# Identity products in TensorE's waits, a moved split of context weights and another order of fp8 inputs, at the entry to a head attention

## The chip, the cores and the metric

One Trainium2 chip, 8 cores, one launch. Each core computes 2 of the 16 sequences and never speaks to another. The metric is the device time in microseconds (us) of the slowest core.

## The reference

A decoder layer with three blocks over x of 16 x 128 x 256, each followed by a residual sum and a layer norm without weights:

```python
x = _layernorm(x + attn(x))              # 32 query heads of 8, 8 key heads, rotary, softmax
x = _layernorm(x + xattn(x, ctx_2048))   # the head attention, below
x = _layernorm(x + ffn(x))               # top 4 of 32 experts, and the chunked experts
```

The middle block takes a layer norm with weights, rounds it to fp8 with four different input scales (q, qx, k, v) and multiplies by fp8 weights; context keys and values come from ctx in f32:

```python
ln_out = _ln(hidden_states, ln_w, ln_b)
q  = _ln(_fp8_linear_pertensor(ln_out, wq, ...), qln_w, qln_b)     # 16 heads of 128
k  = _ln(_fp8_linear_pertensor(ln_out, wk, ...), kln_w, kln_b)     # 8 groups
v  = _fp8_linear_pertensor(ln_out, wv, ...)
qx = _ln(_fp8_linear_pertensor(ln_out, wqx, ...), qxln_w, qxln_b)
kx, vx = split(cond @ w_kv_x.T); kx = _ln(kx, kxln_w, kxln_b)
cat = concat([gqa(q, k, v), gqa(qx, kx, vx)])
return fp8(cat / proj_smooth) @ wproj.T * (proj_in_scale * proj_w_scale)
```

## The kernel before, in words

Stage A is the first attention, stage L the layer norms and the fp8 rounding between, stage B the head attention, stage C the experts. Each engine runs its own program, written out by hand in `build` (L95 to L148); semaphores order them. Where f32 precision is wanted on the faster fp32r products, a matrix is split into a high part (ScalarE copies it to fp32r) and a low part (VectorE or GpSimd subtracts the high part), and TensorE adds the products of both.

**Stage L.** For each of the 2 batches b: VectorE takes moments, GpSimd the root (L159 to L167, `root`), VectorE applies the norm; twice, the second time into z (L719). TensorE turns z (L724), ScalarE applies the layer norm's weights (L731), VectorE rounds for all four kinds at once (L742 to L752, `rounds`, the fp8 rounding by adding and subtracting a magic number). ScalarE makes the high parts x_h kind by kind (L735, `highs`), VectorE the low parts x_l (L754, `lows`); after each kind a semaphore is raised, in the order q, qx, k, v.

**Stage B** goes over 4 pairs of groups, 2 batches and 2 sides (s = 0 self, s = 1 context): 16 halves h in the order of pair, batch, side; two halves are a unit. For a half: `project_q` (q or qx) and `project_kv` (k and v, or the context's kx and vx) on TensorE (L1084, L1085; L1102 to L1104), moments on VectorE (L969, L973), roots on GpSimd (L837 to L844), norms on ScalarE (L901, L907), only for half 0 the norm of k on VectorE (L980), turns of q and k on TensorE (L1112, L1120), copies with weights on ScalarE (L919, L922), scores (L1130), maxima on VectorE (L987), exponentials on ScalarE (L929), reciprocal sums on VectorE (L992), weights on GpSimd (L851), turns of the probabilities (L1139), the weighted sum (L1146), output product (L1156).

A half's products wait for x_l by count: `product` waits until the semaphore has passed the kind's number. The context products of pair gp wait until 2 (gp + 1) halves of context weights are split.

**Context weights.** Of each pair, two halves c. SP loads them into wc_raw (two buffers, L685); ScalarE makes the high part (L894), GpSimd the low part (L832, `split_low`). The loads of pairs 2 and 3 wait on SP's queue until 2 and 4 low parts are done; behind them on the same queue stand the router's gate (L1269) and the experts' tiles (L1273), the first eight of which wait for nothing but the end of stage A.

**Order around the change.** GpSimd: roots of batch 0, both low parts of pair 0 (`first_low`), roots of batch 1, loads of pair 1's projection weights (L809, L812, issued by GpSimd), roots of half 0, both low parts of pair 1 (L856, L857), roots of half 1, then the loop over H with the low parts of pairs 2 and 3 in fixed places (`lows_at`). VectorE: z of batch 0, the end of stage A mixed in, rounding and low parts of batch 0 around the norms of batch 1, moments of half 0, rounding of batch 1, norm of k, moments of half 1, maxima of half 0, low parts of batch 1. TensorE: the last turns and products of stage A, half 0's projections, turn of z of batch 1, half 1's projections, turns of half 0, scores of half 0, projections of half 2.

Identity products are there already in stage A: four products of the identity with itself ahead of a score (L484), whose result nobody reads.

Of the kernel before, what the change touches and what calls it, by code (L numbers as in the profile page):

```python
# [67 lines left out]
def build(nc, a, ctx):  # L68

    def sem(name):
        return ctx.enter_context(nc.semaphore(name))

    def place(stack, side):
        return lambda name, shape, dt: stack.enter_context(nc.sbuf_tensor("sb_" + name, shape, dt, side=side))

    banks = [ctx.enter_context(nc.psum_tensor(f"bank{i}", [P, 512], F32)) for i in range(8)]
    sb = place(ctx, "left")  # L80
    xres = sb("xres", [P, NB, D], F32)
    stats = sb("stats", [P, NB, 6], F32)
    ident = sb("ident", [P, P], F32)
    norm = Norm(sb, sem)

    with ExitStack() as right:
        with ExitStack() as left:
            A = stage_a(nc, a, sem, left, banks, xres, stats, ident)
            early = early_buffers(place(right, "right"))
        L = stage_l(nc, a, sem, banks, xres, stats, ident, norm, early)  # L90
        B = stage_b(nc, a, sem, sb, banks, xres, ident, early, A.done)
        late = late_buffers(sb)
    C = stage_c(nc, a, sem, place(ctx, "right"), banks, xres, stats, ident, norm, late, A.done, B)

    with nc.Block() as block:  # L95

        @block.sync
        def _(sp):
            A.sync(sp)
            L.sync(sp)  # L100
            C.sync(sp)

        @block.gpsimd
        def _(pool):
            A.gpsimd(pool, L.split_context)
            L.set_up_more(pool)
            B.load_first(pool)
            L.gpsimd(pool, 0)
            B.first_low(pool)
            L.gpsimd(pool, 1)  # L110
            B.gpsimd(pool, C.load_sel)
            C.gpsimd(pool)

        @block.scalar
        def _(act):
            end_a = A.scalar(act, lambda act: B.split_pair(act, 0))
            L.affine(act, 0)
            end_a()
            L.highs(act, 0)
            L.affine(act, 1)  # L120
            B.split_pair(act, 1)
            B.scalar(act, lambda act: L.highs(act, 1), C.split_first)
            C.scalar(act)

        @block.vector
        def _(dve):
            end_a = A.vector(dve, L.set_up)
            norm.moments(dve, stats, 0)
            L.first_norm(dve, 0)
            L.second_norm(dve, 0)  # L130
            end_a(0)
            L.rounds(dve, 0)
            end_a(1)
            norm.moments(dve, stats, 1)
            L.lows(dve, 0, range(2))
            L.first_norm(dve, 1)
            L.lows(dve, 0, range(2, KINDS))
            L.second_norm(dve, 1)
            B.vector(dve, lambda dve: L.rounds(dve, 1), lambda dve: L.lows(dve, 1), lambda dve, part: C.enter(dve, 0, part))
            C.vector(dve)  # L140

        @block.tensor
        def _(pe):
            end_a = A.tensor(pe)
            L.tensor(pe, 0)
            end_a()
            B.tensor(pe, lambda pe: L.tensor(pe, 1), C.end_of_b)
            C.tensor(pe)  # L148
# [514 lines left out]
def stage_l(nc, a, sem, banks, xres, stats, ident, norm, e):  # L663
# [6 lines left out]
    c_high, c_low, set_up_done = sem("c_high"), sem("c_low"), sem("l_set_up")  # L670
    l_dve = sem("l_dve")
    bank_z = (banks[0], banks[7])
    constants = ((e.ln_wb, a["ln_wb"]), (e.in_scale, a["in_scale"]), (e.w_scale, a["w_scale"].to_broadcast([P, KINDS])),
                 (e.smooth, a["smooth"]), (e.norm_w, a["norm_w"]), (e.norm_b, a["norm_b"]),
                 (e.out_scale, a["out_scale"].to_broadcast([P, 2])))
# [58 lines left out]

    def highs(act, b):  # L735
        act.wait_ge(xq_ready, b + 1)
        for kind in range(KINDS):
            for c in range(KC):
                ins = act.activation(e.x_h[:, b, kind, c, :], e.xq[:, b, kind, c, :], ACT.Copy, scale=e.fold[:, kind, c:c + 1])
            ins.then_inc(x_high, 1)  # L740
# [10 lines left out]
        link(dve.tensor_tensor(flat(e.total[:]), flat(e.y[:]), flat(e.magic[:]), ALU.add))  # L751
        dve.tensor_tensor(flat(e.xq[:, b]), flat(e.total[:]), flat(e.magic[:]), ALU.subtract).then_inc(xq_ready, 1)  # L752

    def lows(dve, b, kinds=range(KINDS)):  # L754
        dve.wait_ge(xq_ready, b + 1)
        for kind in kinds:
            dve.wait_ge(x_high, KINDS * b + kind + 1)
            for c in range(KC):
                ins = dve.scalar_tensor_tensor(out=e.x_l[:, b, kind, c, :], in0=e.xq[:, b, kind, c, :], scalar=e.fold[:, kind, c:c + 1],  # L759
                                               in1=e.x_h[:, b, kind, c, :].bitcast(F32), op0=ALU.mult, op1=ALU.subtract)  # L760
            ins.then_inc(x_low, 1)

    e.wc_loaded, e.wc_split, e.c_low, e.x_low, e.set_up_done = wc_loaded, wc_split, c_low, x_low, set_up_done
    s = Stage()
    s.sync, s.split_context, s.set_up, s.gpsimd, s.tensor = sync, split_context, set_up, gpsimd, tensor
    s.set_up_more = set_up_more
# [4 lines left out]
def stage_b(nc, a, sem, sb, banks, xres, ident, e, a_done):  # L771
# [51 lines left out]


    highs_at = {4 * gp - 7 + c: (gp, c) for gp in range(2, PAIRS) for c in range(KC)}
    lows_at = {4 * gp - 6 + c: (gp, c) for gp in range(2, PAIRS) for c in range(KC)}
    loads_w8_at = {4 * gp - 6: gp for gp in range(2, PAIRS)}
    loads_wp_at = {4 * gp: gp for gp in range(2, PAIRS)}

# [4 lines left out]
    def gpsimd(pool, load_more):  # L834
        link = Chain(pool, b_pool, 1).link

        def roots(h):  # L837

            s = h % 2
            pool.wait_ge(var_ready, h + 1)  # L840
            pool.tensor_scalar(nmean[:, s], mv[:, s, :, 0], -1.0, None, ALU.mult)
            link(pool.tensor_scalar(nvar[:, s], mv[:, s, :, 1], EPS, None, ALU.add))
            link(pool.tensor_tensor(nrstd[:, s], nvar[:, s], e.minus_half[:], ALU.pow))  # L843
            pool.tensor_tensor(nbias[:, s], nmean[:, s], nrstd[:, s], ALU.mult).then_inc(rstd_ready, 1)  # L844

        def weights(h):
            s = h % 2
            pool.wait_ge(recip_ready, h + 1)
            for g in range(2):
                own = slice(g * XH, (g + 1) * XH)  # L850
                pool.tensor_tensor(probs[:, s, own], probs[:, s, own], ap_bcast(precip[:, s, own], 2, P), ALU.mult).then_inc(p_ready, 1)  # L851

        load_rest(pool)
        pool.wait_ge(b_pool, 1)
        roots(0)
        for c in range(KC):  # L856
            split_low(pool, 1, c)  # L857
        roots(1)
        for H in range(HALVES):
            if H == 1:  # L860
                roots(3)
            weights(H)
            if H == 0:
                roots(2)
            if H == 4:
                load_more(pool)
            if H in loads_w8_at:
                gp = loads_w8_at[H]
                pool.wait_ge(f_ready, 2 * 2 * NB * (gp - 1))
                load_w8(pool, gp)  # L870
            if H in loads_wp_at:
                gp = loads_wp_at[H]
                pool.wait_ge(y_ready, NB * (gp - 1))
                load_wp(pool, gp)
            if H >= 1 and H + 3 < HALVES:
                roots(H + 3)
            if H in lows_at:
                split_low(pool, *lows_at[H])
# [193 lines left out]
    def tensor(pe, meanwhile, at_end):  # L1072
# [5 lines left out]
            product(bank_q[s][:], b, gp, s, ("q", "qx")[s], PH * XD).then_inc(f_ready, 1)  # L1078

        def product(out, b, gp, kind, name, width):  # L1080
            pe.wait_ge(e.x_low, KINDS * b + kind + 1)
            cols = slice(COLS[name], COLS[name] + width)
            for c in range(KC):
                pe.matmul(out, e.x_h[:, b, kind, c, :], w8[gp % 2][:, c, cols], start=(c == 0), stop=False)  # L1084
                mm = pe.matmul(out, e.x_l[:, b, kind, c, :], w8[gp % 2][:, c, cols], start=False, stop=(c == KC - 1))  # L1085
            return mm
# [55 lines left out]
        def weigh(h):  # L1142
# [4 lines left out]
                               pT[:, s, g * XH:(g + 1) * XH, :].rearrange("p h t -> p (h t)"), start=True, stop=True)  # L1147
            mm.then_inc(o_ready, 1)

        def out_product(U, halves=range(2)):  # L1150
            gp = U // NB
            pe.wait_ge(cat_ready, U + 1 + halves[0])
# [5 lines left out]
            if halves[-1] == 1:  # L1158
                mm.then_inc(y_ready, 1)

        project_q(0)
        project_kv(0)
        meanwhile(pe)
        project_q(1)
        project_kv(1)
        turn_q(0)
        turn_k(0)
        for H in range(HALVES - 2):
            scores(H)
            if H == 1:  # L1170
                project_q(3)
                project_kv(3)
            if H % 2 == 1 and H >= 5:
                out_product((H - 5) // 2)
            if H >= 1:
                weigh(H - 1)
            if H == 0:
                project_q(2)
                project_kv(2)
            turn_q(H + 1)  # L1180
            turn_k(H + 1)
            if H >= 1 and H + 3 < HALVES:
                project_q(H + 3)
                project_kv(H + 3)
            turn_p(H)
# [455 lines left out]
```

## Time and profile before

| | us |
|---|---|
| median of the runs shown (292.78 to 293.24, 3 runs) | 293.15 |
| the profiled execution's own time | 292.65 |
| its span on the slowest core, core 2 | 290.8 |
| span of the other cores | 289.0 to 290.6 |

The profile is of one execution; times in it count from the span's start on core 2, unless a row names another core. The busy time of an engine is the time in which it worked; "idle before" is how long it stood still before an instruction, and the name behind the arrow is the instruction that ended the wait. The granted clock is TensorE's, 1.00 for 2.4 GHz and 0.50 for 1.2 GHz. PE is TensorE, PEld its weight loads, DVE VectorE, ACT ScalarE, POOL GpSimd, SP the engine whose queue loads most tiles. A product in f32 of 128 columns shows as two instructions.

### The profile page before, as it was taken

Reading aid. Unit: us, or ns where it says so; the run is one execution under the profiler, and the core shown is the slowest. Engines: PE = TensorE matmul, PEld = TensorE weight load, DVE = VectorE, ACT = ScalarE, POOL = GpSimd, SP = SyncE. Lnnn points to the kernel's source line nnn. Section 1 sums busy time; section 2 is a strip of 40 time slices with the busy share of each in tenths; the row PEclk is TensorE's granted clock in tenths of the full one; section 3 lists DMA queues with packets and bytes.
Section 4 is the critical chain, followed back from the end, with each engine's and each line's share of the span. In section 5 each row is a group of like instructions: output and inputs, shape, how many; then the busy total and the mean of one; then the engine's idle time right before and its main releaser. Section 6 shows DMA issues by size and latency. Waiting matters only on the chain.

```text
span 290.8 us, 4948 instructions; the slowest of 8 cores (289.0 to 290.8 us)
## 1 busy us (share of the span) xinstructions
PE 239.9 (82%) x1560; PEld 204.7 (70%) x1560; DVE 190.7 (66%) x565; ACT 189.8 (65%) x535; POOL 164.0 (56%) x199
## 2 busy tenths in 40 slices
PE   3779986394788998999999566599898999999991
PEld 1356653173577777878787443498898999999991
DVE  1668776987655677787877687575545555555554
ACT  1289983436789989989889852076564665566620
POOL 3195004257355795786767321159864988888722
PEclk9989999668699999999999985569999999999998
DMA  4534800228960609324002101317735476551001
GB/s 107 126 143 112 181 0 0 72 108 215 264 217 0 219 0 349 125 106 75 0 0 43 31 1 55 110 51 179 199 117 164 123 200 169 173 167 42 0 2 36
DMA packets 11147, 31.13 MB, mean 107 GB/s; under 512 B 2545, under 2 KB 4338, under 8 KB 10482
## 3 DMA queue, kind: packets, MB, share of 16 engines
q1 hardware_dynamic: 9280, 19.53, 23.5%
q0 software_dynamic: 1296, 11.01, 13.5%
q10 hardware_dynamic: 546, 0.27, 0.3%
q8 instruction: 13, 0.21, 0.3%
q14 instruction: 12, 0.10, 0.1%
HBM read 32.65 MB, written 0.26 MB: 113 GB/s over the span
## 4 chain that ended last, share of the span: by engine, by line
PE 51%; ACT 19%; DVE 17%; POOL 6%; issue 4%; DMA 1%; POOLq 0%; ACTq 0%; DVEq 0%
PE bank L1505 7%; PE bank L1506 7%; PE bank L1507 7%; ACT sb_probs L266 4%; PE bank L1146 3%; ACT sb_normed L901 3%; PE bank L1522 3%; PE bank L1524 3%; PE bank L1523 3%; PE bank L1084 3%; ACT sb_b_probs L929 2%; PE bank L1085 2%; PE bank L1514 2%; PE bank L1156 2%; ACT sb_normed L907 2%
## 5 line engine op out<-in xcount | busy, mean ns | idle before, releaser
L1299 POOL TENSOR_TENSOR sb_e_wl<-sb_e_raw,sb_e_wh 128x768 fp32r<-128x768 f32 x37 | 69.0, 1872 | 24.4 <-ACT sb_e_wh L1315 24.4
L1505 PE MATMUL bank<-sb_x_h,sb_e_wh 128*128 128x256 f32 x160 | 46.0, 288 | 0.0
L1506 PE MATMUL bank<-sb_x_h,sb_e_wl 128*128 128x256 f32 x160 | 45.8, 286 | 0.0
L1507 PE MATMUL bank<-sb_x_l,sb_e_wh 128*128 128x256 f32 x160 | 45.7, 286 | 0.0
L1353 ACT ACTIVATE sb_e_hid_h<-bank 128x256 fp32r<-128x256 f32 x40 | 15.4, 385 | 33.3 <-DVE bank L1447 31.1
L1315 ACT ACTIVATE sb_e_wh<-sb_e_raw 128x768 fp32r<-128x768 f32 x40 | 33.7, 844 | 0.0
L1505 PEld LDWEIGHTS bank<-sb_x_h,sb_e_wh 128*128 128x128 f32 x160 | 31.3, 196 | 0.0
L1506 PEld LDWEIGHTS bank<-sb_x_h,sb_e_wl 128*128 128x128 f32 x160 | 31.2, 195 | 0.0
L1507 PEld LDWEIGHTS bank<-sb_x_l,sb_e_wh 128*128 128x128 f32 x160 | 31.2, 195 | 0.0
L851 POOL TENSOR_TENSOR sb_b_probs<-sb_b_probs,sb_b_precip 128x256 f32<-128x256 f32 x32 | 19.8, 639 | 19.3 <-DVE sb_b_precip L992 19.3
L1449 DVE TENSOR_TENSOR sb_e_hid_l<-bank,sb_e_hid_h 128x256 fp32r<-128x256 f32 x40 | 17.0, 425 | 19.5 <-ACT sb_e_hid_h L1353 19.5
L1084 PE MATMUL bank<-sb_w,sb_xq_h 128*128 128x512 f32 (+1 forms) x64 | 24.9, 401 | 5.4 <-DVE sb_xq_l L759 5.4
L969 DVE BATCH_NORM_STATS2 sb_b_st<-bank 128x6 f32<-128x128 f32 x96 | 22.0, 285 | 10.8 <-PE bank L1085 7.5
L165 POOL TENSOR_SCALAR sb_ln_veps<-sb_ln_mv 128x1 f32<-128x1 f32 x8 | 3.1, 384 | 44.7 <-DVE sb_ln_mv L170 44.6
L929 ACT ACTIVATE sb_b_probs<-bank,sb_b_negmax 128x128 f32<-128x128 f32 x64 | 23.0, 393 | 8.0 <-DVE sb_b_negmax L987 8.0
L901 ACT ACTIVATE sb_normed<-bank,sb_b_nbias,sb_b_nrstd 128x128 f32<-128x128 f32 x64 | 24.2, 476 | 4.3 <-POOL sb_b_nbias L844 4.3
L1447 DVE TENSOR_TENSOR bank<-sb_e_gated,bank 128x256 f32<-128x256 f32 x40 | 17.1, 428 | 11.5 <-PE bank L1514 11.5
L843 POOL TENSOR_TENSOR sb_b_nrstd<-sb_b_nvar,sb_b_minus_half 128x6 f32<-128x6 f32 x16 | 22.9, 1430 | 1.3
L1522 PE MATMUL bank<-sb_e_wh,sb_e_hid_h 128*128 128x256 f32 x80 | 22.8, 285 | 0.8 <-DVE sb_e_hid_l L1449 0.8
L1396 DVE TENSOR_TENSOR sb_e_gated<-sb_e_sg,bank 128x256 f32<-128x256 f32 x40 | 16.9, 422 | 9.5 <-PE bank L1507 6.8
L1146 PE MATMUL bank<-sb_b_pT,sb_vv 128*128 128x256 f32 x64 | 18.3, 411 | 5.6 <-ACT sb_b_pT L935 5.5
L1085 PE MATMUL bank<-sb_w,sb_xq_l 128*128 128x512 f32 (+1 forms) x64 | 22.7, 372 | 0.0
(196 smaller groups left out, 674.5 us busy)
## 6 DMA issues: line engine op xcount, KB each, us to landing
sb_e_raw<-w_tiles SPq DMA_DIRECT2D x40, 384.0 KB, 3.5
sb_w<-w_pairs POOLq DMA_DIRECT2D x4, 1536.0 KB, 8.8
sb_sel<-sel POOLq DMA_DIRECT2D x1, 2560.0 KB, 11.3
sb_wc_raw<-wc_pairs SPq DMA_DIRECT2D x4, 512.0 KB, 5.3
sb_wp<-wproj_pairs POOLq DMA_DIRECT2D x4, 512.0 KB, 8.8
sb_xT<-xT SPq DMA_DIRECT2D x1, 256.0 KB, 4.1
sb_w_o<-w_oT SPq DMA_DIRECT2D x1, 256.0 KB, 3.1
sb_xres<-x SPq DMA_DIRECT2D x1, 256.0 KB, 4.7
```

The source lines that it names most:

```text
L843: link(pool.tensor_tensor(nrstd[:, s], nvar[:, s], e.minus_half[:], ALU.pow))
L901: ins = act.activation(normed[:, s, i, :], bank_q[s][:, i * XD:(i + 1) * XD], ACT.Identity, bias=nbias[:, s, i:i + 1], scale=nrstd[:, s, i ...
L929: ins = act.activation(probs[:, s, i, :], bank_s[s][:, i * P:(i + 1) * P], ACT.Exp, bias=negmax[:, s, i:i + 1], accum_out=psum_[:, s, i:i ...
L1084: pe.matmul(out, e.x_h[:, b, kind, c, :], w8[gp % 2][:, c, cols], start=(c == 0), stop=False)
L1085: mm = pe.matmul(out, e.x_l[:, b, kind, c, :], w8[gp % 2][:, c, cols], start=False, stop=(c == KC - 1))
L1146: mm = pe.matmul(bank_s[s][:, g * XH * P:(g + 1) * XH * P], vv[h % 3][:, g, :], pT[:, s, g * XH:(g + 1) * XH, :].rearrange("p h t -> p (h ...
L1299: pool.tensor_tensor(w_l[k][:], e.raw[t % RAWS][:], w_h[k][:].bitcast(F32), ALU.subtract).then_inc(w_ready, 1)
L1315: act.activation(w_h[k][:], e.raw[t % RAWS][:], ACT.Copy).then_inc(w_high, 1)
L1505: pe.matmul(bank[:, 0:NT], w_h[k][:, col], e.x_h[:, c, :], start=(c == 0), stop=False)
L1506: pe.matmul(bank[:, 0:NT], w_l[k][:, col], e.x_h[:, c, :], start=False, stop=False)
L1507: mm = pe.matmul(bank[:, 0:NT], w_h[k][:, col], e.x_l[:, c, :], start=False, stop=(c == KC - 1))
L1522: pe.matmul(out, hid_h[p][:, own(b)], wd_h, start=(t == 0), stop=False)
```

## The change

Four edits:

- TensorE multiplies the identity by itself in four places of stage B's beginning: 9 times before half 0's projections, 10 times after half 1's projections (both into the bank T_KO), 3 times before the scores of half 0 and 7 times before the projections of half 2 (both into a bank of scores). No wait stands ahead of them; nobody reads the results.
- GpSimd splits pair 0's low parts after the roots of batch 1, not before.
- GpSimd splits pair 1's low parts in the loop, at H = 0 and H = 1 (at the end of the turn, like those of later pairs), not between the roots of halves 0 and 1.
- The fp8 inputs' high and low parts are made in the order q, k, v, qx.

```diff
             L.gpsimd(pool, 0)
+            L.gpsimd(pool, 1)
             B.first_low(pool)
-            L.gpsimd(pool, 1)
             B.gpsimd(pool, C.load_sel)
...
+    USED = (0, 2, 3, 1)
...
-        for kind in range(KINDS):
+        for kind in USED:
             for c in range(KC):
                 ins = act.activation(e.x_h[:, b, kind, c, :], ...
...
-        for kind in kinds:
-            dve.wait_ge(x_high, KINDS * b + kind + 1)
+        for turn in turns:
+            kind = USED[turn]
+            dve.wait_ge(x_high, KINDS * b + turn + 1)
...
+    e.x_turn = {kind: turn for turn, kind in enumerate(USED)}
...
-    lows_at = {4 * gp - 6 + c: (gp, c) for gp in range(2, PAIRS) for c in range(KC)}
+    lows_at = {max(4 * gp - 6, 0) + c: (gp, c) for gp in range(1, PAIRS) for c in range(KC)}
...
         roots(0)
-        for c in range(KC):
-            split_low(pool, 1, c)
         roots(1)
...
-            pe.wait_ge(e.x_low, KINDS * b + kind + 1)
+            pe.wait_ge(e.x_low, KINDS * b + e.x_turn[kind] + 1)
...
+        def keep_busy(bank, times):
+
+            for _ in range(times):
+                pe.matmul(bank[:, 0:P], ident[:], ident[:], start=True, stop=True)
...
+        keep_busy(T_KO, 9)
         project_q(0)
         project_kv(0)
         meanwhile(pe)
         project_q(1)
         project_kv(1)
+        keep_busy(T_KO, 10)
         turn_q(0)
         turn_k(0)
+        keep_busy(bank_s[1], 3)
         for H in range(HALVES - 2):
             scores(H)
...
             if H == 0:
+                keep_busy(bank_s[1], 7)
                 project_q(2)
                 project_kv(2)
```

## Rows read from the trace of the kernel before

**Rows 1.** The head of the profile's page.

```profile
span 290.8 us, 4948 instructions; the slowest of 8 cores (289.0 to 290.8 us)
```

**Rows 2.** Windows, core 2: length, busy us of each engine, clock, DMA share, GB/s.

```profile
53.57:63.81 10.24, 6.22 (x20) 4.65 (x19) 9.24 (x33) 3.67 (x12) 3.16 (x8) 0.50 0.15 54
65.47:70.64 5.17, 1.10 (x6) 0.62 (x6) 5.03 (x14) 2.80 (x7) 4.25 (x4) 1.00 1.00 246
70.64:77.46 6.82, 5.16 (x18) 4.51 (x19) 4.18 (x20) 6.25 (x24) 3.27 (x6) 0.50 0.85 210
84.00:100.00 16.00, 14.35 (x90) 12.42 (x90) 8.77 (x40) 15.99 (x54) 11.38 (x20) 1.00 0.29 99
158.40:165.20 6.80, 4.61 (x30) 3.48 (x29) 4.16 (x9) 6.74 (x25) 1.97 (x4) 1.00 0.37 70
186.69:193.52 6.83, 6.70 (x31) 6.73 (x32) 3.99 (x18) 4.34 (x10) 1.39 (x1) 0.50 0.23 60
```

**Rows 3.** Timeline of TensorE: start, length, line, operation, shapes, [idle before, releaser].

```profile
49.96 0.47 PE L554 MATMUL bank<-sb_ident,sb_oT 72*128 72x72 f32 x4 [0.68 <-ACT sb_oT L280]
...
58.02 0.77 PE L1084 MATMUL bank<-sb_w,sb_xq_h 128*128 128x512 f32 x1 [4.01 <-DVE sb_xq_l L759]
...
63.94 0.39 PE L1102 MATMUL bank<-sb_wc_h,sb_c_h 128*128 128x512 f32 x1
...
68.49 0.66 PE L1112 MATMUL bank<-sb_ident,sb_normed 128*128 128x128 f32 x4 [3.03 <-ACT sb_normed L901]
...
70.91 2.08 PE L1130 MATMUL bank<-sb_kTb,sb_qTb 128*128 128x128 f32 x8 [1.10 <-ACT sb_kTb L922]
74.38 0.76 PE L1084 MATMUL bank<-sb_w,sb_xq_h 128*128 128x512 f32 x1 [1.40 <-DVE sb_xq_l L759]
...
77.73 0.60 PE L1112 MATMUL bank<-sb_ident,sb_normed 128*128 128x128 f32 x4
...
85.66 0.48 PE L1084 MATMUL bank<-sb_w,sb_xq_h 128*128 128x512 f32 x1
...
87.63 0.60 PE L1139 MATMUL bank<-sb_ident,sb_b_probs 128*128 128x128 f32 x4
88.07 1.06 PE L1130 MATMUL bank<-sb_kTb,sb_qTb 128*128 128x128 f32 x8
```

**Rows 4.** Timeline of ScalarE.

```profile
66.93 1.51 ACT L901 ACTIVATE sb_normed<-bank,sb_b_nbias,sb_b_nrstd 128x128 f32<-128x128 f32 x4 [2.50 <-POOL sb_b_nbias L844]
...
81.37 1.51 ACT L901 ACTIVATE sb_normed<-bank,sb_b_nbias,sb_b_nrstd 128x128 f32<-128x128 f32 x4 [1.77 <-POOL sb_b_nbias L844]
...
86.85 0.63 ACT L894 ACTIVATE sb_wc_h<-sb_wc_raw 128x512 fp32r<-128x512 f32 x1
```

**Rows 5.** Timeline of VectorE.

```profile
49.48 1.35 DVE L174 TENSOR_SCALAR sb_z<-sb_xres,sb_ln_mv,sb_ln_rstd 128x256 f32<-128x256 f32 x1 [0.99 <-POOL sb_ln_rstd L167]
...
60.48 0.41 DVE L174 TENSOR_SCALAR sb_z<-sb_xres,sb_ln_mv,sb_ln_rstd 128x256 f32<-128x256 f32 x1
...
66.86 1.80 DVE L752 TENSOR_TENSOR sb_xq<-sb_l_total,sb_l_magic 128x1024 bf16<-128x1024 bf16 x1
```

**Rows 6.** Timeline of GpSimd.

```profile
49.42 2.53 POOL L832 TENSOR_TENSOR sb_wc_l<-sb_wc_raw,sb_wc_h 128x512 fp32r<-128x512 f32 x2
...
60.41 0.64 POOL L809 DMA_DIRECT2D sb_w<-w_pairs  x1
...
63.36 0.27 POOL L841 TENSOR_SCALAR sb_b_nmean<-sb_b_mv 128x6 f32<-128x6 f32 x1 [1.77 <-DVE sb_b_mv L973]
```

**Rows 7.** Stage A's identity line: count, duration min/median/max in ns, first and last start.

```profile
L484 PE MATMUL bank<-sb_ident x8: 273/275/275, 14.7 to 15.5; 128*128 128x128 f32 x8
```

**Rows 8.** Timeline of SP's queue.

```profile
51.98 18.17 SPq L685 DMA_DIRECT2D sb_wc_raw<-wc_pairs  x2
...
71.25 5.15 SPq L1273 DMA_DIRECT2D sb_e_raw<-w_tiles  x8
```

**Rows 9.** Windows of core 5, columns as in the windows of core 2.

```profile
190.85:193.00 2.15, 2.15 (x20) 2.15 (x20) 1.94 (x9) 1.68 (x4) 2.15 (x2) 1.00 0.00 0
```

More of the change, by code:

```diff
@@ L752, in rounds, with lows @@
         dve.tensor_tensor(flat(e.xq[:, b]), flat(e.total[:]), flat(e.magic[:]), ALU.subtract).then_inc(xq_ready, 1)
-    def lows(dve, b, kinds=range(KINDS)):
+    def lows(dve, b, turns=range(KINDS)):
         dve.wait_ge(xq_ready, b + 1)
-        for kind in kinds:
-            dve.wait_ge(x_high, KINDS * b + kind + 1)
+        for turn in turns:
+            kind = USED[turn]
+            dve.wait_ge(x_high, KINDS * b + turn + 1)
             for c in range(KC):
```

## The prediction

> **What bounds the kernel now.** I read the head of the page first: the profiled core takes 290.8 us [rows 1], and its own run 292.65 us, so 1.85 us lie around the span. The median of the runs shown, 293.15 us, is 0.5 us above that run; I sum against the 292.65 and add the 0.5 at the end. Then I read the page's line of the granted clock, and the windows view around its two dips [rows 2]. The reader is to see that TensorE stands at 0.50 (1.2 GHz) from 53.57 to 63.81, at full clock (2.4 GHz) for a short while, and at 0.50 again from 70.64 to 77.46. That is the entry to the head attention: stage A has ended, and unit 0 can't start before the layer norm, the fp8 rounding and the split of batch 0 are done. A second dip lies where the experts begin (186.69 to 193.52); nothing in the diff stands there.
>
> The chain of waits through the entry runs over three engines, so I read each engine's timeline. TensorE [rows 3] waits 4.01 us for the low part of q, 3.03 us for the normed q of unit half 0, 1.10 us for its keys and 1.40 us for batch 1's q. Between these it works at half clock: scores of half 0 take 2.08 us at 70.91 against 1.06 at 88.07; the q, k and v products of batch 1 run from 74.38 to 77.73, 3.35 us, against 1.97 for the same shapes from 85.66 to 87.63. ScalarE [rows 4] can't norm half 2 before 81.37, and from 84 to 100 it is busy 15.99 of 16.00 us [rows 2]. So the path is: entry until ScalarE begins half 2, from there ScalarE. What brings its 81.37 forward comes off the end; what doesn't is hidden.
>
> **The change, step by step.** *First split moved behind batch 1's roots.* GpSimd's split of pair 0 takes 2.53 us from 49.42 [rows 6]. The layer norm z of batch 0 on VectorE starts 0.06 later and takes 1.35 us, where batch 1's, beside no such work, takes 0.41 [rows 5]. Without the split z ends 0.94 earlier, at 49.9; TensorE, however, turns heads until 50.43 [rows 3] before it can turn z. Gain 50.83 - 50.43 = 0.4, and all of batch 0's rounding and splitting moves with it: q's first product from 58.02 to 57.6.
>
> *Nine identities.* The eight passes of the four identities in stage A start over 0.8 us [rows 7], 0.114 each, two to a product: 0.23 us at full clock, 0.46 at half. Nine take 2.1 or 4.1 us in a wait of 4.01. Even at half clock they cost nothing, or 0.1. What they buy is TensorE at work ahead of its real products. Whether the clock then stays up or comes back is not shown by any row; the ends are half clock as now and full clock from 57.6 on. I take full: in the row nearest to it, 158.40 to 165.20, TensorE works 4.61 of 6.80 us with pauses and the clock holds [rows 2].
>
> *Order of kinds.* k's and v's inputs come second and third instead of third and fourth. While the products were slow this hid; at full clock batch 0's products end at about 60.1: the last low part ends where z of batch 1 starts, 60.48 less 0.4 [rows 5], v's one kind (about half a us) before it, and v's products behind that.
>
> *z of batch 1.* The split now starts where batch 1's root ends, just as it did for batch 0, so I move the 1.35 us from one batch to the other: z of batch 1 ends at 61.4. Behind it on VectorE are the moments of half 0. They end where they do now, near 63.2; GpSimd waits for them until 63.36 today [rows 6]. So the 0.94 takes back the gain of 0.4 there. Between no collision and a full one I take the full one, by that row.
>
> *GpSimd's queue.* It now does the split, 60.0 to 62.5, then issues the two weight loads of pair 1, 0.64 us for the first [rows 6] and as much for the other, to 63.8, then the roots of half 0, which begin at 63.36 now. They end at 66.9 now [rows 4], stretched by VectorE's rounding beside them. New end between 66.9 and 67.6; taken 67.2, 0.3 later. The context product of half 1 needs the split: 62.5 is ahead of its 63.94. On the other side, pair 1's split (two halves) no longer stands behind those roots. The rounding's last step, 1.80 us at 66.86 [rows 5], stalls as z did; it loses about 0.9 of that, and the norm of k and the copy of v behind it no longer hold up ScalarE. Scores of half 0 then start between 70.2 and 70.9; I take 70.6, 0.3 earlier.
>
> *Ten and three identities.* At full clock the context product ends near 64.4, ten end at 66.7, inside the gap that ends at 68.5 or later; three take 0.7 in the wait of 1.10. Cost nothing; at half clock ten take 4.6 and stand in the way by 0.5. If the clock holds, the scores take 1.06 instead of 2.08: they end at 71.65 instead of 72.99.
>
> *Seven identities.* 1.6 us, to 73.3. The low part of batch 1's q, which ends at 74.3 now [rows 3], comes behind the scores' maxima, and so 1.3 earlier, at 73.0; the products start at 73.3 (the identities cost 0.3 here) and end at 75.4 instead of 77.73. **That is 2.3 us earlier**, and half 2's moments, roots and norm follow.
>
> *Pair 1's split moved to halves 0 and 1.* 1.25 us each on GpSimd. The first half lies behind the roots of half 2, where GpSimd waits anyway. The second stands ahead of the weights of half 2 and of the context product of half 5, which waits for it: between 0 and all of its 1.25. GpSimd is busy 11.38 us of the 16 from 84 to 100 [rows 2], so most of it falls into pauses; taken 0.3.
>
> *SP's queue.* Its load of pair 2 waits for the first split and starts at about 62.5, not 51.98 [rows 8]; it is used at 86.85 [rows 4]. The load of pair 3, the gate and the first eight expert tiles (71.25 now) wait for the last half of pair 1's split, near 90. The tiles serve the experts, at 187: no cost. For a while they meet the loads of pair 2's projection weights; 0 taken.
>
> **Sum:** -2.3 + 0.3 = -2.0; 292.65 - 2.0 + 0.5 = **291.15 us**. One bound more: on core 5 the clock is back at 190.85 [rows 9], on core 2 only at 193.52 [rows 2]. A program that arrives earlier may meet either. Half of those 2.7 us is 1.3; if core 5 is ahead by all of 1.8 [rows 1], half of the rest is 0.4. I take 0.7, up or down.
>
> **The rivals.** *The clock falls once more before the scores.* Now it falls at 70.64 with TensorE busy 1.10 of the 5.17 us before, all transposes [rows 2]. The three identities may be too few. Then scores take 2.08, the seven identities run at half clock until it returns, near 74 as TensorE no longer pauses; they end at 75.0, the products at 77.0. That is 0.75 earlier, less 0.3: 292.65 - 0.45 + 0.5 = 292.7, or 292.4 if the second split costs nothing. For it: the wait for ScalarE's norm is not removed, and ten identities end 2 us ahead of it. Against it: the clock held through the pauses of 158.40 to 165.20 [rows 2].
> The Trainium skill (TensorE: Matmul & The Clock Gate, Part 4: PE-mode transpose) says that transposes don't count as busy for the clock the way products do. By that rule this rival would be the outcome, since the turns of q and k just ahead of the scores would not help the three identities. No row here separates the two.
>
> *Slower: identities at half clock, in the way.* If the clock isn't up when the context product of half 1 ends (65.47 now), ten take 4.6, to 70.1 against 68.49; three and seven take 4.6 in waits of 1.10 and 1.40. Without a return of the clock that is +1.6 and +2.1, less 0.4. It decides from the point at which an identity takes 0.46 rather than 0.23 after 65. The clock would return on the way, so I put half of it: +1.6, 294.7 us. Against: at half clock the nine alone fill the wait before, and TensorE was busy without pause when the clock came back at 63.81.
>
> *Gain eaten on GpSimd.* Split and two issues ahead of half 0's roots, and the rounding beside them: if the roots end at 68.5, scores start at 71.9, and what full clock gives back (2.3) is spent up to the last half microsecond. 293.0 us.
>
> **Chances.** Forecast 0.47; the clock falls once more 0.27; eaten 0.13; slower 0.13. A measurement of this kernel tells 0.2%, 0.6 us, from no change. The forecast is faster; of the first rival 0.13 is faster, 0.12 the same, 0.02 slower; of the eaten gain 0.03 faster, 0.10 the same. That makes 0.63, 0.22 and 0.15. The range goes down to the sum with both favourable bounds (0.7 for the clock's return, 0.6 for scores at 70.2 and a split that costs nothing): 289.9; up to 293.6, which takes in the first rival and the eaten gain, and leaves out most of the slower one.
>
> **What would show it.** In the new profile: clock at 1.00 at the first product of q; z of batch 0 at 0.41 and z of batch 1 near 1.35; roots of half 0 ending by 67.6; the clock at the scores of half 0 (this parts forecast and first rival); the products of batch 1's q, k, v over by 75.4; ScalarE's norm of half 2 near 79.1. Wrong, if TensorE's identities are running when a real product could start, if ScalarE comes to half 2 earlier and the end does not, or if the second half of pair 1's split shows as the wait of the context product.

## The result and the profile after

The changed kernel takes 291.39 us (median) against 292.96 for the kernel before in the same measurement: ratio 0.9945, interval 0.9928 to 0.9962, so faster by about half a per cent. Where some executions of a kernel fell into a slower state of the chip (300.44 us in one of the four here), the median takes them in and the ratio leaves them out; without them the medians are 291.34 us here and, further down, 293.20 for the moved splits alone, 289.17 for 16 and 6 identities and 291.10 for the moves without identities. The profiled execution took 291.26 us; its spans by core are below, in the view that lists span and granted clock of every core.

```profile
core 0: 287.0 us, clock 0.967
...
core 3: 289.4 us, clock 0.941
...
core 6: 286.5 us, clock 0.966
```

The mean over the eight cores fell by 2.3 us (290.0 to 287.7), the slowest core only by 1.4 (290.8 [rows 1] to 289.4). Why these differ is the main thing to read here. I call **the entry** the stretch from TensorE's last turn of heads to ScalarE's norm of half 2; before it is 81.37 - 49.96 = 31.41 us on core 2 [rows 3, 4], and 31.3 to 31.7 on all eight. (Expectations that give some 45 or 42 us for it count from the turns of batch 0's heads, about 13.6 us further ahead; the differences are the same.)

TensorE's timeline on core 3, the slowest (start, length, line, operation, shapes, [idle before, releaser]):

```profile
50.73 0.47 PE L554 MATMUL bank<-sb_ident,sb_oT 72*128 72x72 f32 x4 [0.68 <-ACT sb_oT L280]
...
54.72 3.28 PE L1154 MATMUL bank<-sb_ident 128*128 128x128 f32 x18
58.11 0.47 PE L1085 MATMUL bank<-sb_w,sb_xq_h 128*128 128x512 f32 x1
...
64.60 2.39 PE L1154 MATMUL bank<-sb_ident 128*128 128x128 f32 x20
69.32 0.66 PE L1113 MATMUL bank<-sb_ident,sb_normed 128*128 128x128 f32 x4 [2.33 <-ACT sb_normed L902]
...
70.03 0.87 PE L1154 MATMUL bank<-sb_ident 128*128 128x128 f32 x6
71.30 2.07 PE L1131 MATMUL bank<-sb_kTb,sb_qTb 128*128 128x128 f32 x8 [0.39 <-ACT sb_kTb L923]
73.17 2.18 PE L1154 MATMUL bank<-sb_ident 128*128 128x128 f32 x14
75.10 0.48 PE L1085 MATMUL bank<-sb_w,sb_xq_h 128*128 128x512 f32 x1
...
77.09 0.66 PE L1113 MATMUL bank<-sb_ident,sb_normed 128*128 128x128 f32 x4
```

The same on core 0:

```profile
49.06 0.47 PE L554 MATMUL bank<-sb_ident,sb_oT 72*128 72x72 f32 x4 [0.68 <-ACT sb_oT L280]
...
62.91 2.39 PE L1154 MATMUL bank<-sb_ident 128*128 128x128 f32 x20
67.65 0.66 PE L1113 MATMUL bank<-sb_ident,sb_normed 128*128 128x128 f32 x4 [2.35 <-ACT sb_normed L902]
...
69.63 1.16 PE L1131 MATMUL bank<-sb_kTb,sb_qTb 128*128 128x128 f32 x8 [0.43 <-ACT sb_kTb L923]
70.63 1.73 PE L1154 MATMUL bank<-sb_ident 128*128 128x128 f32 x14
72.19 0.47 PE L1085 MATMUL bank<-sb_w,sb_xq_h 128*128 128x512 f32 x1
...
74.73 0.66 PE L1113 MATMUL bank<-sb_ident,sb_normed 128*128 128x128 f32 x4 [0.44 <-ACT sb_normed L902]
```

From the last turn to the scores both cores need 20.57 us (before: 70.91 - 49.96 = 20.95 [rows 3]). Then they part: scores take 1.16 on core 0 and 2.07 on core 3, and on core 3 the seven identities run partly at half clock and last until batch 1's products begin. The windows view (length, busy us of each engine, clock, DMA share, GB/s) says why; first core 3, then core 0:

```profile
53.63:57.04 3.41, 3.41 (x15) 3.13 (x14) 3.24 (x7) 0.58 (x2) 0.00 (x0) 0.50 0.00 0
64.60:70.70 6.10, 3.77 (x33) 3.55 (x31) 5.33 (x20) 2.46 (x7) 3.22 (x6) 1.00 0.87 265
70.70:74.11 3.41, 3.02 (x15) 2.81 (x14) 0.70 (x2) 2.88 (x10) 1.76 (x3) 0.50 1.01 271
...
173.10:190.16 17.06, 10.99 (x43) 8.48 (x44) 11.27 (x31) 4.31 (x11) 2.85 (x5) 0.50 0.25 71
```

```profile
62.91:69.63 6.72, 3.93 (x33) 3.55 (x32) 5.35 (x20) 3.06 (x8) 3.76 (x7) 1.00 1.05 328
69.63:74.20 4.57, 4.57 (x34) 4.28 (x34) 3.37 (x13) 4.57 (x19) 1.66 (x3) 1.00 0.44 67
```

On core 3 the clock is back (1.00, 2.4 GHz) from 57.04, falls again (0.50, 1.2 GHz) at 70.70, and returns at 74.11; on core 0 it holds through. The engine had done nearly the same on both: 3.77 us of work in 6.10, 3.93 in 6.72. By the traces of the single cores the clock holds on cores 0, 1, 5, 6 and 7, with entries of 28.75 to 28.77 us, and falls on cores 2, 3 and 4, with 29.67 to 29.97. On cores 2 and 4 it fell earlier in the work, about the turns of q and k, and was back within the scores (1.50 and 1.91 us; timelines not shown).

The other engines on core 3, each engine's timeline. VectorE and GpSimd show where the stalled instruction went [rows 5, 6], ScalarE the norm of half 2 [rows 4]:

```profile
50.27 0.41 DVE L174 TENSOR_SCALAR sb_z<-sb_xres,sb_ln_mv,sb_ln_rstd 128x256 f32<-128x256 f32 x1 [0.99 <-POOL sb_ln_rstd L167]
...
60.56 1.35 DVE L174 TENSOR_SCALAR sb_z<-sb_xres,sb_ln_mv,sb_ln_rstd 128x256 f32<-128x256 f32 x1
...
63.14 0.51 DVE L974 BATCH_NORM_AGGREGATE sb_b_mv<-sb_b_st 128x2 f32<-128x6 f32 x6
...
66.98 0.69 DVE L753 TENSOR_TENSOR sb_xq<-sb_l_total,sb_l_magic 128x1024 bf16<-128x1024 bf16 x1
```

```profile
60.50 2.56 POOL L835 TENSOR_TENSOR sb_wc_l<-sb_wc_raw,sb_wc_h 128x512 fp32r<-128x512 f32 x2
62.99 0.64 POOL L812 DMA_DIRECT2D sb_w<-w_pairs  x1
...
64.25 0.69 POOL L844 TENSOR_SCALAR sb_b_nmean<-sb_b_mv 128x6 f32<-128x6 f32 x1
...
67.06 0.68 POOL L847 TENSOR_TENSOR sb_b_nbias<-sb_b_nmean,sb_b_nrstd 128x6 f32<-128x6 f32 x1
...
80.62 1.30 POOL L835 TENSOR_TENSOR sb_wc_l<-sb_wc_raw,sb_wc_h 128x512 fp32r<-128x512 f32 x1
...
90.52 1.28 POOL L835 TENSOR_TENSOR sb_wc_l<-sb_wc_raw,sb_wc_h 128x512 fp32r<-128x512 f32 x1
```

```profile
80.70 1.50 ACT L902 ACTIVATE sb_normed<-bank,sb_b_nbias,sb_b_nrstd 128x128 f32<-128x128 f32 x4 [1.57 <-POOL sb_b_nbias L847]
```

Set against core 2 before, core 3's span is put together so: heads turned 0.77 later (50.73 against 49.96), ahead of anything that the change touches (the clock is low from 19.50 to 26.32 in its stage A, on core 2 before from 19.44 to 22.85); entry 1.44 shorter (29.97 against 31.41); from the norm of half 2 to the end 0.7 shorter (208.7 against 209.4). Together -1.4, and the spans differ by 1.4. The last part goes with the clock at the experts, which is back at 190.16, not 193.52 [rows 2], or 109.5 us after that norm, not 112.2. No run varies this alone, but the cores of the changed kernel agree: back after 110.8 us, core 1 needs 208.8 to the end; back after 112.3, core 4 needs 209.5.

### The profile page after: what moved, and what is told of

Same layout as the page of the kernel before. It is cut to its first block, busy times and chain, and to the rows that moved or that the text cites. A ratio compares the mean times of both kernels' runs of the same rounds, so it can differ in the third digit from the quotient of the medians.

```text
span 289.4 us, 5064 instructions; the slowest of 8 cores (286.5 to 289.4 us)
## 1 busy us (share of the span) xinstructions
PE 244.5 (84%) x1618; PEld 210.2 (73%) x1618; DVE 189.7 (66%) x565; ACT 189.5 (65%) x535; POOL 162.8 (56%) x199
## 4 chain that ended last, share of the span: by engine, by line
PE 50%; ACT 20%; DVE 15%; POOL 9%; issue 4%; DMA 1%; POOLq 0%; ACTq 0%; DVEq 0%
PE bank L1515 6%; PE bank L1517 6%; PE bank L1516 6%; ACT sb_normed L902 4%; PE bank L1147 3%; PE bank L1532 3%; ACT sb_probs L266 3%; PE bank L1534 3%; PE bank L1533 3%; ACT sb_b_probs L930 2%; POOL sb_b_nrstd L846 2%; POOL sb_wc_l L835 2%; PE bank L1524 2%; PE bank L1162 2%; ACT sb_normed L908 2%
## 5 line engine op out<-in xcount | busy, mean ns | idle before, releaser
L1516 PE MATMUL bank<-sb_x_h,sb_e_wl 128*128 128x256 f32 x160 | 45.2, 283 | 0.0
L1516 PEld LDWEIGHTS bank<-sb_x_h,sb_e_wl 128*128 128x128 f32 x160 | 30.6, 191 | 0.0
L1517 PEld LDWEIGHTS bank<-sb_x_l,sb_e_wh 128*128 128x128 f32 x160 | 30.6, 191 | 0.0
L1534 PE MATMUL bank<-sb_e_wh,sb_e_hid_l 128*128 128x256 f32 x80 | 22.7, 283 | 0.0
L1533 PE MATMUL bank<-sb_e_wl,sb_e_hid_h 128*128 128x256 f32 x80 | 22.5, 282 | 0.0
```

The costliest lines, as they stand in the source:

```text
L1516: pe.matmul(bank[:, 0:NT], w_l[k][:, col], e.x_h[:, c, :], start=False, stop=False)
L1517: mm = pe.matmul(bank[:, 0:NT], w_h[k][:, col], e.x_l[:, c, :], start=False, stop=(c == KC - 1))
L1533: pe.matmul(out, hid_h[p][:, own(b)], wd_l, start=False, stop=False)
L1534: mm = pe.matmul(out, hid_l[p][:, own(b)], wd_h, start=False, stop=(t == TILES - 1))
```

## The experiments

All times of one group stand against the kernel before on the same chip; kernels of different groups are to be compared by their ratios. After each result stands the entry over the eight cores, from the traces of one profiled execution.

**Which part does it? Four kernels that take the change apart.** First the changed kernel without its identities:

```diff
-        keep_busy(T_KO, 9)
...
-        keep_busy(T_KO, 10)
...
-        keep_busy(bank_s[1], 3)
...
-                keep_busy(bank_s[1], 7)
```

> The changed kernel without its four groups of identity products; moved splits and new order stay. Theory A (the identities bring back the clock, and that is the gain): clock at 0.50 at the first product of q and at the scores of half 0 again, scores 2.07 us long on every core, entry from the turned heads to ScalarE's norm of half 2 as long as in the kernel before within 0.5 us; 292.5 to 293.3 us. Theory B (the moved splits and the order bring the gain, the clock is incidental): 291.2 to 291.8 us, as the changed kernel.

Measured: 293.17 us, ratio 0.9993 (0.9982 to 1.0004); entry 31.1 to 31.7. The clock is down where it was before. On its core 1:

```profile
63.44:70.27 6.83, 2.38 (x13) 1.54 (x11) 5.69 (x20) 3.13 (x8) 3.87 (x7) 1.00 0.96 238
70.27:77.09 6.82, 5.19 (x18) 4.54 (x19) 3.77 (x14) 6.26 (x24) 2.66 (x4) 0.50 0.71 147
```

The second row answers to the row from 70.64 to 77.46 before [rows 2]: 5.19 us of TensorE's work instead of 5.16, at the same clock. Placed as they are here, the moves alone are worth nothing.

Then the kernel before with nothing but the four groups of identities added, at the same four places:

> The kernel before with the four groups of identity products alone; splits and order as before. Theory A: clock back before or at the first product of q, z of batch 0 at 1.35 us and z of batch 1 at 0.41, entry shorter by 1.0 to 2.6 us; 290.5 to 292.0 us. Theory B: the entry stays within 0.5 us of before, 292.5 to 293.5 us.

Measured: 290.23 us, ratio 0.991 (0.9887 to 0.9933); entry 28.3 where the clock holds throughout (cores 0, 1, 5, 7), 28.9 on core 6, where it is low from 57.35 to 60.77, 29.2 to 29.3 on cores 2, 3 and 4, where it falls before the scores. The time is a little below the range of Theory A, and where the clock holds the entry is 3.1 us shorter, more than its 1.0 to 2.6. There the identities alone bring an entry 0.44 us shorter than the whole change.

Then the kernel before with nothing but the moved splits:

```diff
+            L.gpsimd(pool, 1)
             B.first_low(pool)
-            L.gpsimd(pool, 1)
...
-    lows_at = {4 * gp - 6 + c: (gp, c) for gp in range(2, PAIRS) for c in range(KC)}
+    lows_at = {max(4 * gp - 6, 0) + c: (gp, c) for gp in range(1, PAIRS) for c in range(KC)}
...
-        for c in range(KC):
-            split_low(pool, 1, c)
```

> The kernel before with the moved splits alone; no identities, old order. Theory A: z of batch 0 0.41 and of batch 1 1.35 us, roots of half 0 a few tenths later, norm of k earlier, the rest at half clock as before: 292.5 to 293.4 us. Theory B: most of the gain of 1.6 us is here, 291.3 to 292.0 us.

Measured: 293.35 us, ratio 0.9998 (0.9987 to 1.001); entry 31.0 to 31.7; z of batch 0 takes 0.41, of batch 1 1.36.

Last the changed kernel with the fp8 inputs in the old order:

```diff
-    USED = (0, 2, 3, 1)
+    USED = (0, 1, 2, 3)
```

> The changed kernel with the old order of kinds (q, qx, k, v). Theory A: batch 0's products end later but still before z of batch 1 comes at 0.94 late, batch 1's v ends 0.1 to 0.2 later: 291.4 to 291.7 us. Theory B (the order is a part of the gain): 0.5 us or more lost, 291.9 us or more.

Measured: 291.16 us, ratio 0.9928 (0.9908 to 0.9948), not to be told from the changed kernel's 0.9945. Entry 28.85 where the clock holds (two cores) and 29.8 to 30.0 where it falls (six): the order is worth some 0.1 us of the entry, as Theory A had it, though the time is below the ranges of both.

**Why does the clock fall again on three cores?** Nineteen identities for the ten, in the gap of 2.33 us that TensorE still waits on core 3:

```diff
-        keep_busy(T_KO, 10)
+        keep_busy(T_KO, 19)
```

> The changed kernel with 19 identities in place of the 10 behind the context product of half 1: at full clock 4.4 us, which ends 0.3 us ahead of the turn of q. Theory A (the clock fell before the scores on three of eight cores because TensorE stood still there): clock at 1.00 at the scores of half 0 and scores 1.16 us on all cores, entry 42.4 us on all cores instead of 42.3 to 43.5; 290.3 to 291.0 us. Theory C (what decides is the share of the stretch after the turns, or the identities get in the way): scores still 2.07 us on some cores or the turn of q later, 291.3 us or more.

Measured: 290.32 us, ratio 0.9913 (0.9898 to 0.9927); entry 28.74 to 28.77 and scores of 1.15 to 1.16 on all eight cores. The timeline of its slowest core, and the window over the stretch:

```profile
64.55 4.40 PE L1154 MATMUL bank<-sb_ident 128*128 128x128 f32 x38
69.28 0.66 PE L1113 MATMUL bank<-sb_ident,sb_normed 128*128 128x128 f32 x4 [0.33 <-ACT sb_normed L902]
...
71.26 1.16 PE L1131 MATMUL bank<-sb_kTb,sb_qTb 128*128 128x128 f32 x8 [0.44 <-ACT sb_kTb L923]
```

```profile
64.55:71.26 6.71, 5.95 (x51) 5.56 (x49) 5.33 (x20) 3.07 (x8) 3.75 (x7) 1.00 0.90 253
```

With the wait filled (5.95 of 6.71 us, against 3.77 of 6.10) no core falls. So it was the rest of the wait for ScalarE's norm that let the clock fall; that wait is needed for the fall but doesn't suffice, as five cores of the changed kernel held through it.

The same four groups as transposes of the identity instead of products:

```diff
-                pe.matmul(bank[:, 0:P], ident[:], ident[:], start=True, stop=True)
+                pe.transpose(bank[:, 0:P], ident[:], ident[:])
```

> The changed kernel with transposes of the identity in place of its products by itself, same shapes, places and numbers. Theory D (transposes count for the clock as products do): clock and entry as in the changed kernel, 42.3 to 43.5 us, 290.9 to 291.8 us. Theory E (they don't count): clock at 0.50 at the first product of q and at the scores on all cores, entry 44.9 us or more, as the identities at half clock may also be in the way; 292.9 to 294.5 us.

Measured: 291.71 us, ratio 0.9961 (0.9943 to 0.9978); entry 29.7 to 30.2 on seven cores, 28.78 on core 6. On its core 5:

```profile
54.18 1.15 PE L1154 MATMUL bank<-sb_ident 128*128 128x128 f32 x9
```

```profile
54.18:57.89 3.71, 1.15 (x10) 0.90 (x8) 3.54 (x10) 1.42 (x5) 0.28 (x2) 1.00 0.00 0
57.89:61.31 3.42, 3.20 (x11) 2.84 (x12) 3.35 (x11) 1.02 (x4) 2.12 (x4) 0.50 0.02 5
```

Behind nine transposes the clock falls at 57.89, as q's products begin; on six of the eight cores it is low in those products, behind the changed kernel's nine identity products on none for longer than the first 0.2 us, without any identities on all eight. But a transpose is one instruction where an f32 product is two, and the nine take 1.15 us where core 0's nine products (not shown) take 2.17. The run can't tell work that counts less from work that lasts half as long. By its time the run lies in the range of Theory D and isn't told from the changed kernel (0.9961 and 0.9945, their intervals overlap). By its clock it is between the two theories: low at q's first products on six cores and at the scores on seven, where E wanted all, and an entry between that of no identities (31.1 to 31.7) and that of products on a core whose clock holds (28.76).

**Which group carries the gain?** The changed kernel with the nine alone (the ten, three and seven taken out), and with the nine alone taken out:

> Leaves out the ten, three and seven identities, keeps the nine. Theory A (the gain is where the products behind half 0's norm run at full clock): the nine bring the clock back at 57, but TensorE then waits 3 us for the norm, the clock falls near 67 to 70 on every core, scores take 2.08, and the stretch from the heads' last turn to the norm of half 2 stays at 31.0 to 31.5 us, as without any identities; 292.9 to 293.3 us. Theory N (the nine carry the gain, since they bring the clock back first): the stretch is 28.8 to 30 on most cores, 291.4 us.

> Leaves out the nine, keeps ten, three and seven. Theory A: the first products run at half clock, which hides; half 0's norm starts as before, 17.0 us after the heads' last turn; the ten bridge the wait, scores take 1.16 on the cores where the clock is back, stretch 28.8 to 30.0; 291.2 to 291.7 us. Theory N: the ten run at half clock, 4.6 us, and push the turn of q by 0.5 or more; stretch over 31; 293 us or more.

Measured: the nine alone 292.94 us, ratio 0.9999 (0.9984 to 1.0013), entry 31.3 to 31.8; without the nine 290.83 us, ratio 0.9921 (0.9904 to 0.9937), entry 28.8 on three cores and 29.6 to 29.7 on five, as Theory A had both, the second time a little below its range. The windows of the nine alone, core 4:

```profile
53.04:62.90 9.86, 6.62 (x41) 5.45 (x40) 9.59 (x32) 4.05 (x12) 5.13 (x8) 1.00 0.01 2
62.90:66.88 3.98, 0.72 (x4) 0.24 (x2) 3.71 (x8) 0.51 (x2) 3.38 (x5) 1.00 0.71 215
66.88:77.12 10.24, 6.66 (x24) 5.61 (x25) 5.93 (x28) 8.74 (x30) 3.26 (x6) 0.50 0.74 173
```

All of batch 0's products run at full clock (first row), and it buys nothing: half 0's norm starts 17.0 us after the last turn, as in the kernel without identities, behind z of batch 1, the split and the roots. Then the engine stands nearly still (0.72 us of work in 3.98, second row), the clock falls and all that counts runs at half. The ten, three and seven together are the gain; no run takes one of the three out by itself.

**Can the moves be made to pay?** Each half of pair 0's split behind z of one batch, by a wait of GpSimd on the count that VectorE raises after z:

```diff
             L.gpsimd(pool, 0)
+            L.after_z(pool, 0)
+            B.first_low(pool, 0)
             L.gpsimd(pool, 1)
-            B.first_low(pool)
+            L.after_z(pool, 1)
+            B.first_low(pool, 1)
```

> The changed kernel with pair 0's split in two places, each half behind the layer norm z of a batch: GpSimd waits for z of batch 0 and splits one half, and after the roots of batch 1 waits for z of batch 1 and splits the other. Theory A (the collision with z of batch 1 and the 1.3 us more of split ahead of half 0's roots cost 0.4 to 0.5 us): both z take 0.41 us, half 0's norm comes 0.5 to 0.9 us earlier after the turned heads, entry 41.5 to 42.0 us where the clock holds; 290.2 to 290.9 us. Rival: the roots of half 0 wait for something else, entry as in the changed kernel, 291.2 to 291.6 us.

Measured: 290.26 us, ratio 0.9907 (0.9893 to 0.9922); z takes 0.41 in both batches; entry 27.83 to 27.84 where the clock holds (four cores), 28.7 to 29.0 where it falls. GpSimd on core 0, whose last turn is at 49.74:

```profile
60.07 1.29 POOL L842 TENSOR_TENSOR sb_wc_l<-sb_wc_raw,sb_wc_h 128x512 fp32r<-128x512 f32 x1 [0.53 <-DVE sb_z L177]
61.30 0.64 POOL L819 DMA_DIRECT2D sb_w<-w_pairs  x1
...
62.56 0.46 POOL L851 TENSOR_SCALAR sb_b_nmean<-sb_b_mv 128x6 f32<-128x6 f32 x1
```

The entry gains 0.9 us because one half less of the split stands in GpSimd's queue ahead of the roots of half 0. They start 12.82 us after the last turn; in the changed kernel 13.52 (64.25 on core 3), right behind the second load, although VectorE had their moments ready at 63.65. By these rows the roots waited for the queue and not for z, so ending z's stall alone would not have moved them; no run does that by itself.

The same, and the two weight loads of pair 1 issued behind the roots of half 0 instead of ahead:

```diff
-        load_rest(pool)
         pool.wait_ge(b_pool, 1)
         roots(0)
+        load_rest(pool)
```

> The version before with GpSimd's two loads of pair 1's projection weights issued behind half 0's roots and not ahead of them. Theory A: half 0's roots start as soon as its moments are there, half 0's norm another 0.5 to 1.0 us earlier, entry 40.9 to 41.5 us where the clock holds; the weights land near 75, ahead of their use at 82; 289.2 to 290.3 us. Rival: rounding of batch 1 on VectorE stretches the roots as much as the loads did, entry as in the version before.

Measured: **288.99 us**, ratio 0.9866 (0.9851 to 0.9881), faster than both kernels; entry 27.10 to 27.13 on all eight cores. Time and entry are both below the ranges of Theory A. The roots of half 0 now start 12.16 us after the last turn and wait for VectorE's moments, not for the queue; GpSimd on core 0, whose last turn is at 49.98:

```profile
62.14 0.53 POOL L851 TENSOR_SCALAR sb_b_nmean<-sb_b_mv 128x6 f32<-128x6 f32 x1 [0.52 <-DVE sb_b_mv L980]
```

TensorE on its slowest core, 4:

```profile
63.14 2.39 PE L1160 MATMUL bank<-sb_ident 128*128 128x128 f32 x20
66.91 0.66 PE L1119 MATMUL bank<-sb_ident,sb_normed 128*128 128x128 f32 x4 [1.38 <-ACT sb_normed L908]
...
68.89 1.16 PE L1137 MATMUL bank<-sb_kTb,sb_qTb 128*128 128x128 f32 x8 [0.44 <-ACT sb_kTb L929]
```

The roots end earlier, so the wait behind the ten shrinks from 2.33 to 1.38 us, and no core's clock falls before the scores with the same ten.

That kernel with 16 for the ten and 6 for the seven, and that kernel without any identities:

> The kernel with the splits behind z and the loads behind the roots, with 16 identities for ten and 6 for seven. The 16 fill the 1.38 us that TensorE still waits for the norm of half 0, and one less stands ahead of batch 1's q. Theory A: clock holds on all cores as it did with ten, stretch 26.9 to 27.1 against 27.12; 288.7 to 289.2 us, not to be told from the run with ten. Rival (the identities themselves cost once the waits are filled): 16 push the turn of q, stretch over 27.3; over 289.3 us.

> The same placing of splits and loads without any identities. Leaves out all four groups. Theory A with additive parts: half 0's norm 15.4 us after the heads' last turn as with identities (17.0 in the changed kernel), scores at half clock; stretch 31.4 less 1.6, 29.6 to 30.0; 291.3 to 291.8 us. Rival (the placing is worth something only once the clock is up): stretch over 30.8; 292.5 us or more.

Measured: 16 and 6, 289.34 us, ratio 0.9863 (0.984 to 0.9886), entry 27.11 to 27.13: nothing more to be had once the clock holds, and filled waits cost nothing. (The entry decides here: the rival wanted over 27.3. The ratios of the two kernels agree, 0.9863 and 0.9866.) Without identities 291.31 us, ratio 0.9936 (0.9916 to 0.9956), entry 29.8 to 30.2. So all the moves in this placing are worth 1.4 us of entry at the old clock (31.4 to 30.0), and the identities 2.7 to 3.1 on top of them. The identities alone gave 3.1 where the clock held, so the parts add to within a few tenths.

## Why the prediction came out as it did

The value was right (291.15 forecast, 291.39 measured; faster forecast, faster measured; 2.0 us off forecast, 1.6 measured). How it was put together was right on five cores and not on the one that set the time.

- **Ten and three, seven identities.** The forecast holds on cores 0, 1, 5, 6 and 7: scores 1.16 (1.06 forecast); batch 1's products begin 1.29 earlier than before, counted from the last turn (23.13 on core 0 against 24.42 on core 2); entry 2.65 shorter (28.76 against 31.41), 2.3 forecast. The forecast was small by two things: its own terms, 73.3 and 1.97, end the products at 75.3 and not at 75.4, and the seven, booked at 0.3, cost nothing there, as VectorE's first low part and the first product stand 0.75 apart on core 0 and 0.76 before (timelines, not shown). On cores 2, 3 and 4 the first rival came true, the clock's second fall: on core 3 scores of 2.07 and clock back at 74.11 ("near 74"). There the norm of half 2 is 1.44 earlier by the entry, where the rival had its products 0.75 earlier. The rival let the seven run at half clock and the products end at 77.0; on core 3 they end 26.49 us after the last turn, 76.45 in the time of core 2, and the seven hold up the products by only 0.33: VectorE's first low part and the first product stand 1.08 apart there (not shown), against the 0.75 of core 0.
- **The chances.** I gave forecast and rival as alternatives for the whole program. In one execution both happen, core by core, and the slowest core is one of those that fell. With all cores holding, as with nineteen identities, the time is 290.32.
- **The clock's return at the experts** was bounded at 0.7 up or down and set at 0. It gave some 0.7 on the slowest core. This and the 0.77 that core 3 lost ahead of the entry nearly cancel; so the median agrees with the forecast partly by chance. The dip itself is longer than the row that I read: on core 2 it begins at 173.04, not at 186.69.
- **Nine identities**: clock at 1.00 at q's first product, as forecast (on core 2 0.2 us into it), and worth nothing in time, as the sum had it, which holds no term for them. The nine alone (0.9999) and without the nine (0.9921, against 0.9945 with them) show that. The cost at half clock was put at nothing, or 0.1; on core 2, where the nine ran at half clock (4.02 us), q's first product came 0.90 later than on the other cores, 8.28 after the last turn. That hid: the norm of half 0 starts at 17.04 there as elsewhere.
- **First split moved**: q's first product stands 7.38 us behind the last turn (seven cores), against 8.06; 0.68 gained, 0.4 forecast. **z of batch 1**: 1.35, as forecast. In the rows, GpSimd's first half of the split runs from 60.50 for 1.28 (half of 2.56), to 61.78, and z, begun 0.06 later, ends at 61.91, 0.13 behind that half. The Trainium skill (SBUF — State Buffer, Who interferes with whom) says that VectorE, in its two-port modes, which a tensor_scalar like z can enter, contends with GpSimd for a pair of ports, that whoever issues first holds it for its whole instruction, and that the other blocks. The trace agrees in that z, begun second, ends only behind GpSimd's instruction, and so do the runs that start the split behind z: 0.41 in both batches. Which mode z ran in no row shows.
- **GpSimd's queue**: roots of half 0 end at 67.74 on core 3, 66.97 in the time of core 2; forecast 67.2, between 66.9 and 67.6. The rounding's last step takes 0.69 instead of 1.80, and scores begin at 70.53 in that time; forecast 70.6. The order of split, loads and roots, however, costs 0.97 that the comparison with the kernel before hides: with identities alone the norm of half 0 starts 16.07 after the last turn on core 0, in the changed kernel 17.04. Against the kernel before the step looked free (16.97), because there half clock held the same roots back; with identities alone, core 6, whose clock is low in the products ahead of them, has 16.64.
- **Pair 1's split**: the first half lies behind the roots of half 2 (80.62), where GpSimd waits anyway, the second from 90.52. From the norm of half 2 to that of half 4 core 3 takes 11.97 us, 12.00 before; cores whose clock held take 12.2. With identities alone, the split in its old place, those cores take 12.13. So the move costs 0.1 at most, not 0.3. **Order of kinds**: 0.1. **SP's queue**: its loads moved as forecast (63.08 and 92.68 on core 3, not shown), and no cost of it shows.
- **The skill's rule** in the first rival, that transposes don't count as busy for the clock as products do (the Trainium skill, TensorE: Matmul & The Clock Gate, Part 4: PE-mode transpose): the three cores that fell, at the turns of q and k or just behind them, don't show it, since on five others the same turns stood there and the clock held. The run with transposes leans towards the rule behind the nine (clock low on six cores, behind products on none) and doesn't settle it, as its transposes also last half as long.

What stays open: why the clock falls on one core and holds on another after the same work. No run here varies the moment at which a core arrives and nothing else.

## What to carry to other kernels

Fill the wait that stands ahead of the work on the critical path, and leave little of it open: with 2.33 us left behind ten identities the clock held on five cores of eight, with 0.33 behind nineteen on all, and on all with 1.38 where the wait itself was shorter. A group of identities ahead of products that nobody waits for is worth nothing, however well it brings the clock back. Then look at what stands ahead of small roots in another engine's queue: half of a split cost 0.9 us of the entry (28.76 to 27.84), two weight loads 0.7 (27.84 to 27.11).

## What the runs showed of the hardware that was not expected

- One program, one execution: the granted clock fell on core 3 behind 3.77 us of work in 6.10 and held on core 0 behind 3.93 in 6.72; which cores fall differs from kernel to kernel (cores 2, 3, 4 after the change; 2, 4, 6, 7 with the split behind z).
- An f32 identity product of 128 columns costs 0.24 us at full clock (2.39 for ten); a transpose of the same size, at 0.13 (1.15 for nine), is half of that.
- From the norm of half 2 to the end the cores of these kernels take 208.3 to 210.1 us, and those of one execution differ by 0.5 (without the nine) to 1.4 us (identities alone). The low clock ahead of the experts ends between 186.1 and 194.9. So a change in the entry is measured through a spread that is nearly as large as the gain of 1.6 us.
- GpSimd's four roots of half 0 took 0.69, 0.40, 1.49 and 0.68 us on core 3 while VectorE rounded batch 1, those of half 1, with VectorE waiting, 0.27, 0.25, 1.36 and 0.20.
